# A four-layer graph network on one core: where the Sage layer of one graph stands beside the attention sums of the next, and how many product tiles these sums have

**Profiler page.** The page is one execution under the profiler, slowest core; times in us unless marked ns, Lnnn a source line. Parts: engine busy times, 40 slices in busy tenths (PEclk is TensorE's granted clock), DMA queues, the critical chain, the costliest instruction groups (busy, mean ns, idle before and its releaser), DMA issues.

```text
span 9109.8 us, 178961 instructions
## 1 busy us (share of the span) xinstructions
PE 5148.5 (57%) x60584; PEld 4779.8 (52%) x60584; DVE 5894.4 (65%) x7002; ACT 4402.1 (48%) x3608; POOL 5128.1 (56%) x5234
## 2 busy tenths in 40 slices
PE   3673750365765668365865667556845667362026
PEld 3672750364755557363865567555745567361025
DVE  5874860386867788486867687687847688581024
ACT  5644730165635566165735566356715566160034
POOL 0004777377764677377764677276764677377630
PEclk9885875687877878687987888788877888686568
DMA  2114332234332533135322433234322433132210
GB/s 99 43 34 124 66 66 25 46 69 113 61 63 65 122 65 80 19 76 133 67 62 66 119 66 83 58 75 101 69 48 66 120 65 80 54 55 58 23 26 29
DMA packets 307180, 629.05 MB, mean 69 GB/s; under 512 B 113553, under 2 KB 165906, under 8 KB 270610
## 3 DMA queue, kind: packets, MB, share of 16 engines
q0 software_dynamic: 91936, 161.87, 16.9%
q1 hardware_dynamic: 212354, 456.38, 14.2%
q10 hardware_dynamic: 2160, 0.06, 0.0%
HBM read 506.89 MB, written 111.15 MB: 68 GB/s over the span
## 4 chain that ended last, share of the span: by engine, by line
POOL 20%; issue 16%; DVE 14%; PE 13%; DMA 8%; ACT 4%; POOLq 2%; DVEq 2%; ACTq 1%; SPq 0%
DMA G<-table,idx 6%; POOL G L552 6%; POOL best L552 5%; PE ps L1413 4%; POOL best L538 4%; PE ps L1386 3%; PE ps L1415 2%; POOL best L535 2%; DVE keys L1077 2%; POOL G L535 2%; ACT Pbuf L689 1%; PE ps L1438 1%; DVE key L1067 1%; POOL best L537 1%; ACT Hn L689 1%
## 5 line engine op out<-in xcount | busy, mean ns | idle before, releaser
L552 POOL DMA_INDIRECT G<-table,idx x1416 | 1502.7, 1061 | 508.5 <-issue 452.7
L1415 PE MATMUL ps<-Hn,AT 128*128 128x99 bf16 x12288 | 1774.5, 216 | 0.0
L1415 PE MATMUL ps<-X,AT 128*128 128x99 bf16 x12288 | 1735.0, 214 | 52.6 <-issue 52.6
L544 POOL DMA_DIRECT2D idx<-lists x433 | 259.3, 599 | 2445.9 <-issue 1964.9
L689 ACT ACTIVATE Hn<-Rb,q 128x2048 int8<-128x2048 f32 x768 | 1485.4, 1988 | 86.6 <-PE ps L1415 82.1
L689 ACT ACTIVATE Pbuf<-Rb,q 128x2048 int8<-128x2048 f32 x768 | 1487.8, 1987 | 18.2 <-PE ps L1415 15.6
L552 POOL DMA_INDIRECT best<-table,idx x1024 | 1093.7, 1068 | 319.4 <-issue 309.3
L1415 PEld LDWEIGHTS ps<-X,AT 128*128 128x128 fp8e4 x12288 | 1243.2, 101 | 57.6 <-issue 57.6
L1415 PEld LDWEIGHTS ps<-Hn,AT 128*128 128x128 fp8e4 x12288 | 1256.5, 102 | 0.0
L1413 PE MATMUL ps<-X,Hn 128*128 128x198 bf16 x6144 | 933.6, 268 | 567.6 <-DVE Hn L937 358.6
L1413 PE MATMUL ps<-Hn 128*128 128x198 bf16 x6144 | 960.3, 272 | 433.0 <-DVE Zs L957 236.0
(11 more groups left out here) (186 smaller groups left out, 11171.7 us busy)
## 6 DMA issues: line engine op xcount, KB each, us to landing
Rb<-in_adj SPq DMA_DIRECT2D x128, 1024.0 KB, 6.3
Rb<-rrows SPq DMA_DIRECT2D x104, 1024.0 KB, 6.3
bytes_A<-A SPq DMA_DIRECT2D x128, 256.0 KB
bytes_AT<-AT SPq DMA_DIRECT2D x128, 256.0 KB
AT<-bytes_AT SPq DMA_DIRECT2D x128, 256.0 KB, 3.6
AT<-bytes_A SPq DMA_DIRECT2D x128, 256.0 KB, 4.6
G<-table,idx POOLq DMA_INDIRECT x1416
h<-Hn SPq DMA_DIRECT2D x16, 1024.0 KB, 4.1
```

What stands on the lines that cost most here:

```text
L544: pool.dma_start(idx[:, slot, :], lists[bass.ds(r, 1)].rearrange("o p k -> (o p) k")).then_inc(idx_in[slot], 16)
L552: pool.indirect_dma_start(out=dst[:, k, :], out_offset=None, in_=table, in_offset=bass.IndirectOffsetOnAxis(ap=idx[:, slot, k:k + 1], axis ...
L1415: ins = pe.matmul(both[:, 0, 0:G], A8[:, jb, at], v[:, 0:G], start=False, stop=jb == T - 1, skip_group_check=True)
```

**Old kernel.**

| what | value |
|---|---|
| time, median of 3 runs | 9122.6 us (9110.27 to 9135.99) |
| the profiled execution: its own time, its span | 9111.52 us, 9109.8 us |
| busy share PE / DVE / ACT / POOL | 57% / 65% / 48% / 56% |
| chain that ended last, by engine: POOL, issue, DVE, PE, DMA | 20%, 16%, 14%, 13%, 8% |
| L1343 first Sage transposes, start of the 8 stages' groups (us) | 1676.5, 2704.4, 3755.3, 4748.0, 5708.5, 6798.3, 7819.6, 8754 |
| L1343 idle before, most of it by the POOL sequencer at L614 | 1146.3 us, of which 1096.9 us |
| L1343 Sage transpose, 128x128 f32 x128 | 293 ns each |
| L718 ACT copy of the transposes x64 | 597 ns each |
| L908 DVE product tile x128 | 2374 ns each, 803.0 us idle before |

**Reference program.**

```python
# layer 0, second half: one attention head of width 128 over the 8 first heads
e2 = leaky_relu(g1[:, :, None] + g2[:, None, :], 0.2); e2 = where(mask, e2, NEG)
x = x + (elu(softmax(e2) @ h2) + h)
# layer 1 (Sage): maximum over the neighbours' rows, two products, a layer norm
h = maximum(_layernorm(x), 0)
mx = where(adj_without_self > 0, h[neighbours], NEG).max(axis=2)
o = h @ W_self + b_self + where(has_neigh, mx, h) @ W_neigh + b_neigh
x = x + relu(_layernorm(o) * gamma + beta)
# layer 2: 4 attention heads of width 32;  layer 3: mean over neighbours
```

**Change tried.** The Sage layer leaves the 16 blocks: PE does all blocks first, then waits for the gather and does the eight pairs of Sage tiles in a row. DVE adds each pair's bias between the operations of `finish`; Sage's statistics, norm and join follow behind the layer norm 1's statistics. ACT's order follows. The product tiles are four, the third in `Rb`, the fourth in the upper half of `xcbuf`. The neighbour list tile made in this stage moves from product tiles 0, 1, 2 to 3, 5, 7.

```diff
-        tiles_P = [Pbuf[:, 0, :], Pbuf[:, 1, :]]
-        free_P = {LA: 2 * T, LB: 2, LC: 2 * T}
+        tiles_P = [Pbuf[:, 0, :], Pbuf[:, 1, :], Rb[:, 1, :], xcbuf[:, T * F:2 * T * F]]
+        free_P = {LA: 2 * T, LB: 4, LC: 2 * T}
...
 # ScalarE, beside
-                    sage_operands(other)
+                    sage_operands(other, range(T // 4))
+                if b is not None:
+                    elu_exp(LB, b, 0)
+                if other is not None:
+                    sage_operands(other, range(T // 4, T // 2))
+                if b is not None:
+                    norm(1, b, X, Hn, ACT.Relu)
+                if other is not None:
                     norm(4, other, Y, Y, ACT.Identity)
                     norm(2, other, X2, Hn2, ACT.Relu)
-                if b is not None:
-                    elu_exp(LB, b, 0)
-                    norm(1, b, X, Hn, ACT.Relu)
...
 # VectorE, finish: after each of its operations behind the sums' eviction
+                beside_it()
...
 # VectorE, beside
-                    weigh(LB, 0, (b + 1) * 16, slice(0, 1), b, between)
+                    weigh(LB, 0, (b + 1) * 16, slice(0, 1), b,
+                          () if other is None else list(zip((3, 5, 7), list_tile(b, LIST_LB))))
+                    finish(LB, b, lone, products)
+
+
+                    statistics(1, b, X)
                 if other is not None:
+                    plain(dve)
+                    dve.wait_ge(M["sage"]["ev"], other * T + (T + 2))
+                    statistics(4, other, Y)
                     joined(other)
-                if b is not None:
-                    finish(LB, b, lone)
-
-
-                    statistics(1, b, X)
...
 # TensorE
-            def sage_step(b, jb):
-
-                if jb == 1:
-                    sage_arrived(b)
-                if 2 <= jb < T // 2 + 2:
-                    sage_product(b, jb - 2)
-                if 1 <= jb < T // 2 + 1:
-                    sage_turned(b, jb - 1)
+            def sage(b):
+
+                sage_arrived(b)
+                for p in range(T // 2):
+                    sage_turned(b, p)
+                    sage_product(b, p)
...
-                sums(LB, b, other)
+                sums(LB, b)
+                if other is not None:
+
+                    plain(pe)
+                    pe.wait_ge(S[LB]["hsc"], b + 1)
+                    sage(other)
```

More of the change, by code:

```diff
@@ L709, in heads, with sage_operands @@
                     elu_exp(LA, b * LA.H + LA.H - 1, LA.H - 1)
-            def sage_operands(b):
+            def sage_operands(b, part):
                 s = M["sage"]
-                with act.Fori(0, T // 2) as tt:
+                for p in part:
                     plain(act)
-                    act.wait_ge(s["T"], b * T + tt * 2 + 2)
-                    act.wait_ge(s["W"], b * T + tt * 2 + 2)
+                    act.wait_ge(s["T"], b * T + (p * 2 + 2))
+                    act.wait_ge(s["W"], b * T + (p * 2 + 2))
                     act.activation(hT[:, :, :, :], ps[:, 6, :].rearrange("p (u k c) -> p u k c", u=2, k=2),
@@ L907, in weigh @@
                     dve.wait_ge(s["pe"], hn * T + (jb + 1))
-                    dve.scalar_tensor_tensor(tiles_P[jb % 2], Rb[:, slot, :], q[:, jb, h], AT[:, jb, :],
+                    dve.scalar_tensor_tensor(tiles_P[jb % free_P[LB]], Rb[:, slot, :], q[:, jb, h], AT[:, jb, :],
                                              ALU.max, ALU.mult).then_inc(s["p"], 1)
@@ L977, in finish_head, with finish, beside_it @@
                 v.end()
-            def finish(L, hn, lone):
+            def finish(L, hn, lone, between):
                 s, C = S[L], L.C
+                waiting = list(between)
+                def beside_it():
+                    if waiting:
+                        waiting.pop(0)()
                 v = Chain(dve, s["pv"], (hn + 2) * POST[L], POST[L])
@@ L1006, in finish @@
                 v(dve.scalar_tensor_tensor(Hn[:, :, :], E, -1.0, Hn[:, :, :], ALU.add, ALU.add))
+                beside_it()
                 v(dve.tensor_tensor(X[:, :, :], X[:, :, :], Hn[:, :, :], ALU.add))
+                beside_it()
                 v.end()
+                while waiting:
+                    beside_it()
             def heads(L, b, lone, lists=None):
@@ L1181, in sage_sums @@
                                   rowsb[:, 0:1, :].broadcast_to([P, 2, F]), ALU.add).then_inc(M["sage"]["ev"], 2)
[L1183 to L1187, removed]
-            def beside(b, other):
[L1191 to L1198, removed]
+            def beside(b, other):
+                products = [] if other is None else [lambda p=p: sage_sums(other, p) for p in range(T // 2)]
                 if b is None:
-                    for at, work in sorted(between, key=lambda part: part[0]):
+                    for work in products:
                         work()
@@ L1362, in sage_arrived, with sums @@
                 pe.wait_ge(x1_in, (b + 1) * 32)
-            def sage_step(b, jb):
-                if jb == 1:
-                    sage_arrived(b)
-                if 2 <= jb < T // 2 + 2:
-                    sage_product(b, jb - 2)
-                if 1 <= jb < T // 2 + 1:
-                    sage_turned(b, jb - 1)
-            def sums(L, hn, other):
+            def sage(b):
[3 more added lines that the diff above has]
+                    sage_product(b, p)
+            def sums(L, hn):
                 s = S[L]
-                if other is not None:
-                    plain(pe)
-                    pe.wait_ge(s["hsc"], hn + 1)
                 for jb in range(T):
@@ L1385, in sums @@
                         c0 = i % L.per_bank * L.width
-                        ins = pe.matmul(ps[:, i // L.per_bank, c0:c0 + L.width], tiles_P[jb % 2][:, i * P:(i + 1) * P], rhs,
+                        ins = pe.matmul(ps[:, i // L.per_bank, c0:c0 + L.width], tiles_P[jb % free_P[LB]][:, i * P:(i + 1) * P], rhs,
                                         start=(jb == 0 and i % L.per_bank == 0), stop=(jb == T - 1), skip_group_check=True)
                     ins.then_inc(s["pe"], 1)
-                    if other is not None:
-                        sage_step(other, jb)
             def head(L, hn, u):
@@ L1501, in beside @@
                 if b is None:
-                    for jb in range(T // 2 + 2):
-                        sage_step(other, jb)
+                    sage(other)
                     return
```

**Predicted.** A loop through POOL (gather, Sage and second attention's end, table write, next gather) was taken to hold most turns. Turn gains of 244 us less 20 us for the last Sage layer, net 224 us, gave 8898 us, range 8820 to 8985.

**After the run.** New time over old: 0.9689, so faster.

The changed kernel took 8842.87 us (median of 4 runs, 8834.32 to 8861.82) against 9119.47 us before (4 runs on the same chip): a ratio of 0.9689, 95% interval 0.966 to 0.9718. The profiled execution took 8839.52 us with a span of 8837.8 us, 272 us less than before.

What follows compares the result with a forecast made beforehand.

Steps and rivals of the forecast that it cites:

- The stretch would shrink to 66 us: POOL's idle time from a gather's end to the next one's first load: 125 us before, about 66 us after.
- the four terms: What is left in POOL's gap: Sage steps 36 us, last `finish` step and statistics 10, root and norm 9, table write 12.
- the eight Sage steps: Behind the gather: transposes, a 0.6 us copy and products in series, some 4.5 us each, 36 us in all.
- The new order behind the blocks: Sage's join and norms go behind layer norm 1, out of POOL's gap, part of the 59 us it should lose.
- The third and fourth product tile bring little by themselves: In the blocks: the fourth tile alone brings little, a block's step being PE's 3.57 us, not DVE's 2.35 us.
- PE's own way round: PE's loop: 14 blocks (50 us) now before the wait, layer 2 about 20 us earlier; some 29 us more a turn.
- 17, 55, 14, -29, 69, 59 and 59: Forecast gains in us turn by turn, the last for the last gather; together 244 us.
- The forecast of 59 us for the sixth turn: Sixth of the turn-by-turn gains, put at 59 us.
- its own rule: Each turn gains the smaller of two: POOL's shorter gap, or PE's wait for the gather less PE's longer loop.
- The last graph's Sage layer, alone, loses 20 us: Behind the last gather: this Sage layer loses its overlap, costing 20 us.
- the sum: Turn gains of 244 us less 20 us for the last graph's Sage layer, net 224 us.
- The forecast of 224 us: Net gain forecast for the whole kernel, giving 8898 us.

**Why the prediction was right.**

The main cause is the one that was named. In most turns of the kernel before, a loop through GpSimd set the pace: gather, Sage layer and end of the second attention, table write, next gather. The change took the 16 blocks of the second attention's sums out of the stretch between two gathers and put them beside the gather, where PE had been waiting. GpSimd's idle stretch fell from 125 us to 53 to 61 us in five of seven turns, 394 us in all, and the kernel went from 9119.47 to 8842.87 us (ratio 0.9689). With the blocks (and the neighbour list tile that DVE makes between them) held back until the gather's end, the order of everything else as changed, the ratio was 0.9934, and the stretches were back at 121 to 127 us in all turns but one: the blocks' place carries most of the gain.

Point by point:

- *The stretch would shrink to 66 us* (the four terms add up to 67). It shrank to 53 to 61 us in five turns. The mis-sized term is the eight Sage steps, put at 36 us in series: with the end of the second attention (`finish`) between them they ended 24 us after the gather.
- *The new order behind the blocks is part of it.* With Sage still woven into the blocks, and only its join and norms behind layer norm 1 (and four product tiles), the stretch was 110 to 113 us in all turns but one and the ratio 0.9931: about 14 of the 70 us.
- *The third and fourth product tile bring little by themselves.* With two tiles the ratio was 0.9719 against 0.9689, the intervals overlapping. They do help the turns in which PE comes after the gather: the idle stretches sum to 568 us with two tiles and 500 us with four. One reading is that PE runs out of product tiles while DVE makes the neighbour list tile; that this is all of it was not tried by itself.
- *PE's own way round grows by 29 us a turn and eats the gain of turns with little waiting.* This step did not hold in size. A turn goes from PE's first Sage transposes for one graph to those for the next; less PE's idle time at its end it is PE's own way. In the first six turns this came out between 19 us shorter and 27 us longer, 3 us longer on average. The seven turns gained 52, 58, 16, -11, 74, 59 and 59 us, where 17, 55, 14, -29, 69, 59 and 59 were forecast: together 307 us, not 244. The forecast of 59 us for the sixth turn did not follow from its own rule: PE's wait at the end of that turn was 49 us before the change, which less 29 us is 20. In the turn that lost, PE came 87 us after the gather, and GpSimd stood idle 146 us: moving work off GpSimd's loop can't help a turn that PE and DVE set.
- *The last graph's Sage layer, alone, loses 20 us.* The end behind the last gather grew by 15 us.
- *What the sum left out: the gathers grew by 105 us, from 7116 to 7221 us.* DVE's product tiles now run while GpSimd gathers, and GpSimd's instructions, the gather's DMA issues among them, wait for them: six small instructions of the maximum over the neighbours' rows that took 3.0 us together with DVE idle took 14.4 us beside product tiles. With the product tiles (and the list tile) held back until the gather's end the gathers took 7074 us. Of the 105 us, 19 us fall in the first gather, which delays all that follows.

So 307 us of turns less 20 us in which the first Sage stage starts later (1696.7 in place of 1676.5) less 15 us at the end are the 272 us between the two profiled spans. The forecast of 224 us had the right largest term; that its total came near is in part luck, because the growth of the gathers, which it left out, stands against two terms that it put too high, the Sage steps and PE's own way.

**What to carry to other kernels.**

When an engine off to the side is the one that the loop waits for, list what stands between its end and its next start, and move everything out that does not need its result; the gain per turn ends where the other engines' own way round is as long. Here moving the blocks beside the gather shortened the stretch but also exposed GpSimd to DVE's instructions, so price the overlap too: look at how long the side engine's instructions take beside the work that is to be moved there.

**What the runs showed of the hardware.**

GpSimd instructions that take 0.29 to 0.72 us with DVE idle took 2.1 to 2.7 us beside DVE's product tiles of about 2.35 us (`scalar_tensor_tensor` with two SBUF inputs, `Rb` and `AT`), as if each had to wait for one of them; beside MAX8 and MATCH_REPLACE8 a 128x512 GpSimd instruction took 1.27 us. The gather's DMA issue took 0.94 us with DVE idle and 2.20 us beside a product tile. The Trainium skill, "SBUF — State Buffer", section "Who interferes with whom", states that a VectorE instruction with two SBUF inputs contends with a GpSimd instruction that reads SBUF. The same page's section "Summary: rules for kernel authors" states that the second of the two to issue is blocked until the first finishes. The trace agrees with both, with 14.4 us in place of 3.0 us for six instructions. DVE pays as well: two product tiles took 5.83 us together (from 1342.20) and one took 2.81 us in the same stretch, against 2.35 us each.
